# Projecting V for four heads at a time into a ten-slot ring, in a Trainium2 attention and feed-forward block

### What is the reference?

```python
# B, S, D = 4, 1024, 256; H, Dh = 16, 128; hidden width 704; all float32
x = x + attention(layernorm(x))
x = x + ffn(layernorm(x))

k = einsum('ihd,bpd->biph', W_K, x);  q and v likewise
scores = einsum('biph,biqh->biqp', k, q), causal, / sqrt(Dh)
z = einsum('biqp,biph->biqh', softmax(scores), v)
out = einsum('df,bqf->bqd', W_O, z_flat)

# ffn: weights rounded to -1, 0, 1 by their mean absolute value
hidden = sigmoid(x @ w1q.T) * (x @ w2q.T);  out = hidden @ w3q.T
```

### What was edited?

From head 4 on, V is projected for four heads at once: a unit ("VV") is one block of 128 keys by 512 columns, six matmuls of 512 columns, where it was two blocks of keys, twelve matmuls of 256. Twenty units become wide, twelve stay as they were (pairs 0 and 1, half of pairs 2 and 7). V lives in one ring of ten slots of 512 columns in place of two buffers of eight slots of 256, the V weights of two neighbouring pairs lie side by side in one tile of 512 columns, and the last head's turned probabilities move from the V buffer into `xT`. In each head the second V unit goes from behind O1 to between QK2 and O1 on PE; on DVE its eviction comes before the next head's first score maximum, and the eviction of O1 comes behind that maximum. POOL splits the weights and rounds the feed-forward pieces ahead of `turned_lo` of the head before, from head 6 on, and each rounding piece comes one head later. The issue of two feed-forward loads moves to the top of SyncE's loop, ahead of the moves of the head.

```diff
 PE_HEAD = [
 ...
-    ("QK", 1, 0), ("QK", 1, 1), ("O", -2, 0), ("QK", 1, 2), ("O", -2, 1), ("V", 0, 1),
+    ("QK", 1, 0), ("QK", 1, 1), ("O", -2, 0), ("QK", 1, 2), ("V", 0, 1), ("O", -2, 1),
 DVE_HEAD = [
-    ("S", 0, 0), ("V", -1, 1), ("S", 0, 1), ("TR", 0, 0), ...
-    ("AE", -2, 0), ("V", 0, 0), ("R", 0, 0), ("QK", 1, 0), ("QK", 1, 1), ("O", -2, 0), ("QK", 1, 2), ("O", -2, 1),
+    ("S", 0, 0), ("O", -3, 1), ("S", 0, 1), ("TR", 0, 0), ...
+    ("AE", -2, 0), ("V", 0, 0), ("R", 0, 0), ("QK", 1, 0), ("QK", 1, 1), ("O", -2, 0), ("QK", 1, 2), ("V", 0, 1),
+WIDE = NG - 3
+V_SLOTS = 10
+SPLIT_FIRST = 6
+SLOT_ORDER = (4, 5, 0, 1, 2, 3, 6, 7, 8, 9)
 def v_step(t, i):
-    return ((t + 1) // HG, i) if t % HG else (t // HG, HG + i)
+    if t < 3:
+        return ("V", 1, HG * (t - 1) + i)
+    if t == 3:
+        return ("V", 2, HG + i)
+    if t < 4 + 2 * WIDE:
+        return ("VV", (t - 4) // 2, HG * (t % 2) + i)
+    return ("V", NG - 1, HG + i)
+def v_slot(pair, kb):
+    kind, c, u = v_maker(pair, kb)
+    if kind == "VV":
+        return SLOT_ORDER[(KB // 2 * c + u) % V_SLOTS], pair % 2
...
 def w_step(t, i):
-    if t % HG == 0:
-        return ("qk_0", t // HG + 1) if i == 0 else ("o", t // HG)
-    return ("qk_1", (t + 1) // HG) if i == 0 else ("v", (t + 3) // HG)
+    if i == 0:
+        return (f"qk_{t % HG}", (t + 1) // HG if t % HG else t // HG + 1)
+    if t < 5:
+        return [("o", 0), ("v", 2), ("o", 1), ("v", 3), ("o", 2)][t]
+    if t == LAST - 1:
+        return "o", NG - 1
+    return ("v", t // HG + 1) if t % HG == 0 else ("o", (t - 1) // HG if t > 5 else NG)
...
-QUANT_SLOT = {4 + FF_FROM + n: (n // 3, n % 3) for n in range(9)}
+QUANT_SLOT = {5 + FF_FROM + n: (n // 3, n % 3) for n in range(9)}
...
-        w_v = {(k, n): sb(f"w_v_{k}_{n}", [P, DT, GW], f32r) for k in range(2) for n in HL}
+        w_v = {n: sb(f"w_v_{n}", [P, DT, 2 * GW], f32r) for n in HL}
-        v = {(b, n): sb(f"v_{b}_{n}", [P, KB, GW], f32r) for b in range(2) for n in HL}
+        v = {n: sb(f"v_{n}", [P, V_SLOTS, 2 * GW], f32r) for n in HL}
-        lastT = {n: v[0, n][:, :, :].rearrange(...) for n in HL}
+        lastT = {n: xT[n][:, :, :].rearrange(...) for n in HL}
...
# SyncE: top of the loop over heads, was its end
             for t in range(LAST):
+                if t in QUANT_SLOT and QUANT_SLOT[t] in ((0, 2), (1, 2)):
+                    n = QUANT_SLOT[t][0] + 1
+                    sp.wait_ge(ff_quant, 3 * n)
+                    load_ff(QUANT_OF[n])
                 sp.wait_ge(tr_done, s_at(t, QT))
...
# GpSimd
             for t in range(H):
+                if t >= SPLIT_FIRST:
+                    for i in range(2 * (t < LAST)):
+                        if w_step(t, i) in W_AT:
+                            split(w_step(t, i))
+                    if t in QUANT_SLOT:
+                        quantise(*QUANT_SLOT[t])
                 for n in range(QT * (t > 0)):
                     turned_lo(t - 1, n)
...
# ScalarE, eviction of a V unit
-                    if h >= 2:
-                        act.wait_ge(av_done, AV_AT["AV", HG * (h - 2) + 1, QT - 1] + 1)
+                    if v_last_reader(kind, h, i) is not None:
+                        act.wait_ge(av_done, AV_AT["AV", v_last_reader(kind, h, i), QT - 1] + 1)
...
# TensorE
+                elif kind == "VV":
+                    kb = KB - 1 - i if h % 2 else i
+                    pj_free(pe, kind, h, i)
+                    if i == 0:
+                        pe.wait_ge(w_split, W_AT["v", h + 3] + 1)
+                    product(pj_bank(kind, h, i)[:, :],
+                            [(lambda n, t=t: xT[n][:, t, kb * P:(kb + 1) * P], lambda n, t=t: w_v[n][:, t, :])
+                             for t in range(DT)]).then_inc(pj_done, 1)
...
-    nc = bacc.Bacc("TRN2", target_bir_lowering=False, num_devices=1)
+    nc = bacc.Bacc("TRN2", target_bir_lowering=False, num_devices=1, dynamic_dma_scratch_size=8192)
```

More of the change, by code:

```diff
@@ L95 @@
 DVE_HEAD = [
-    ("S", 0, 0), ("V", -1, 1), ("S", 0, 1), ("TR", 0, 0), ("TR", 0, 1), ("S", 0, 2), ("S", 0, 3), ("TR", 0, 2), ("TR", 0, 3),
-    ("AE", -2, 0), ("V", 0, 0), ("R", 0, 0), ("QK", 1, 0), ("QK", 1, 1), ("O", -2, 0), ("QK", 1, 2), ("O", -2, 1),
+    ("S", 0, 0), ("O", -3, 1), ("S", 0, 1), ("TR", 0, 0), ("TR", 0, 1), ("S", 0, 2), ("S", 0, 3), ("TR", 0, 2), ("TR", 0, 3),
+    ("AE", -2, 0), ("V", 0, 0), ("R", 0, 0), ("QK", 1, 0), ("QK", 1, 1), ("O", -2, 0), ("QK", 1, 2), ("V", 0, 1),
 ]
 DVE_AFTER = [
[1 row of a table removed]
[1 row of a table added]
     ("T", 15, 1), ("R", 15, 1), ("O", 13, 0), ("AE", 15, 0), ("O", 13, 1), ("T", 15, 2), ("AE", 14, 0), ("T", 15, 3),
@@ L138, in tile_of, with v_maker, v_last_reader @@
     return n if h == BY_HALF else QT - 1 - n
+WIDE = NG - 3
+V_SLOTS = 10
+SPLIT_FIRST = 6
+SLOT_ORDER = (4, 5, 0, 1, 2, 3, 6, 7, 8, 9)
 def v_step(t, i):
-    return ((t + 1) // HG, i) if t % HG else (t // HG, HG + i)
-def w_step(t, i):
-    if t % HG == 0:
-        return ("qk_0", t // HG + 1) if i == 0 else ("o", t // HG)
-    return ("qk_1", (t + 1) // HG) if i == 0 else ("v", (t + 3) // HG)
+    if t < 3:
[5 more added lines that the diff above has]
+    return ("V", NG - 1, HG + i)
+def v_maker(pair, kb):
+    if pair < 2 or (pair == 2 and kb >= KB // 2) or (pair == NG - 1 and kb >= KB // 2):
+        return ("V", pair, kb // 2)
+    c = pair - 2 if (pair - 2) % 2 == kb // (KB // 2) else pair - 3
+    return ("VV", c, KB - 1 - kb if c % 2 else kb)
+def v_slot(pair, kb):
+    kind, c, u = v_maker(pair, kb)
+    if kind == "VV":
+        return SLOT_ORDER[(KB // 2 * c + u) % V_SLOTS], pair % 2
+    if kb >= KB // 2 and pair in (0, NG - 1):
+        return 4 + (kb - KB // 2) // 2, kb % 2
+    return kb + (2 if kb >= KB // 2 else 0), pair % 2
+def v_last_reader(kind, c, u):
+    if kind == "VV":
+        return 2 * c + 1 + 2 * (u // 2)
+    return 2 * WIDE + 1 if c == NG - 1 else None
+def w_step(t, i):
+    if i == 0:
[5 more added lines that the diff above has]
+    return ("v", t // HG + 1) if t % HG == 0 else ("o", (t - 1) // HG if t > 5 else NG)
 def all_steps(before, head, after, extra):
@@ L157, in all_steps @@
         for kind, at, i in head:
+            if t + at < 0:
+                continue
             if kind == "V":
-                step = (kind, *v_step(t + at, i))
+                step = v_step(t + at, i)
             else:
@@ L189 @@
 DVE_STEPS = all_steps(DVE_BEFORE, DVE_HEAD, DVE_AFTER, LIMITS)
-PJ = [s for s in PE_STEPS if s[0] in ("V", "QK", "O", "T")]
+PJ = [s for s in PE_STEPS if s[0] in ("V", "VV", "QK", "O", "T")]
 PJ_AT = {s: n for n, s in enumerate(PJ)}
 AV_AT = {s: n for n, s in enumerate(s for s in PE_STEPS if s[0] == "AV")}
-HI_AT = {s: n for n, s in enumerate(s for s in ACT_STEPS if s[0] in ("V", "QK", "T"))}
+HI_AT = {s: n for n, s in enumerate(s for s in ACT_STEPS if s[0] in ("V", "VV", "QK", "T"))}
 Z_AT = {s: n for n, s in enumerate(s for s in ACT_STEPS if s[0] == "AE")}
-assert PJ == [s for s in DVE_STEPS if s[0] in ("V", "QK", "O", "T")]
-assert list(HI_AT) == [s for s in PJ if s[0] in ("V", "QK", "T")]
+assert PJ == [s for s in DVE_STEPS if s[0] in ("V", "VV", "QK", "O", "T")]
+assert list(HI_AT) == [s for s in PJ if s[0] in ("V", "VV", "QK", "T")]
 assert list(Z_AT) == [s for s in DVE_STEPS if s[0] == "AE"]
@@ L236, in build @@
         k = {n: sb(f"k_{n}", [P, S], f32r) for n in HL}
-        v = {(b, n): sb(f"v_{b}_{n}", [P, KB, GW], f32r) for b in range(2) for n in HL}
+        v = {n: sb(f"v_{n}", [P, V_SLOTS, 2 * GW], f32r) for n in HL}
         probs = [sb(f"probs_{b}", [P, PROBS_AT[QT]]) for b in range(2)]
         probsT = {n: sb(f"probsT_{n}", [P, KB, Q], f32r) for n in HL}
-        lastT = {n: v[0, n][:, :, :].rearrange("p a b -> p (a b)").rearrange("p (n q) -> p n q", q=Q) for n in HL}
+        lastT = {n: xT[n][:, :, :].rearrange("p a b -> p (a b)").rearrange("p (n q) -> p n q", q=Q) for n in HL}
         z = {(b, n): sb(f"z_{b}_{n}", [P, Q], f32r) for b in range(2) for n in HL}
@@ L371, in flat4, with w_v_of, v_heads, v_made_last @@
             return t[:, :, :, :].rearrange("p a b c -> p (a b c)")
-        def w_raw(part):
-            return raw_o[:, :] if part == "o" else raw_qkv[:, {"qk_0": slice(0, QKW), "qk_1": slice(QKW, 2 * QKW),
-                                                              "v": slice(2 * QKW, 2 * QKW + VW)}[part]]
+        def w_v_of(n, g):
+            return w_v[n][:, :, g % 2 * GW:(g % 2 + 1) * GW]
+        def v_heads(n, h, kb):
+            slot, at = v_slot(h // HG, kb)
+            at = at * GW + h % HG * DH
+            return v[n][:, slot, at:at + DH]
+        def v_made_last(pair, r):
+            return max((v_maker(pair, 2 * r + b) for b in range(2)), key=PJ_AT.get)
+        def v_made(n, kind, c, u):
+            if kind == "VV":
+                slot = SLOT_ORDER[(KB // 2 * c + u) % V_SLOTS]
+                return v[n][:, slot, :].rearrange("p (a b) -> p a b", b=GW)
```

(53 more changed lines are left out.)

### What does the profiler show before the change?

How to read it: one execution, slowest core, us unless ns; L and a number is a source line. 1 busy time by engine, 2 the same in 40 slices (tenths; PEclk the granted TensorE clock), 3 DMA queues, 4 the chain that set the end, 5 groups by cost and what they waited for, 6 DMA issues and landing times.

```text
span 286.4 us, 5266 instructions; the slowest of 8 cores (285.7 to 286.4 us)
## 1 busy us (share of the span) xinstructions
PE 280.3 (98%) x1770; PEld 254.5 (89%) x1770; DVE 217.1 (76%) x447; ACT 186.7 (65%) x363; POOL 186.3 (65%) x155
## 2 busy tenths in 40 slices
PE   7999999999999999999999999999999999999995
PEld 7878988888989898989989898989898999899995
DVE  5778798787868777787868787777868686576874
ACT  1558688677795956667667667676665756584452
POOL 3603869755738196987969696979798786481200
PEclk9999999999999999999999999999999999999999
DMA  7851666748666454545475353447352513300002
GB/s 175 220 165 38 165 136 172 173 107 227 136 183 163 127 129 108 133 103 132 116 192 166 82 143 105 119 126 196 105 129 71 128 45 95 92 2 1 0 2 73
DMA packets 19690, 34.23 MB, mean 120 GB/s; under 512 B 4624, under 2 KB 6672, under 8 KB 19664
## 3 DMA queue, kind: packets, MB, share of 16 engines
q1 hardware_dynamic: 19136, 32.79, 45.3%
q0 software_dynamic: 384, 0.98, 1.4%
q10 hardware_dynamic: 144, 0.13, 0.1%
HBM read 13.70 MB, written 0.52 MB: 50 GB/s over the span
## 4 chain that ended last, share of the span: by engine, by line
PE 85%; DVE 4%; SPq 4%; DMA 2%; ACT 2%; issue 2%; POOL 1%; DVEq 0%; POOLq 0%; ACTq 0%
PE pj L805 38%; PE scores L805 17%; PE z_bank L940 16%; PE scores L971 4%; SPq L432 4%; DMA arena<-probs 2%; PE pj L981 2%; PE z_bank L822 2%; PE pj L816 2%; PE scores L908 1%; PE z_bank L925 1%; DVE probs L749 1%; PE pj L893 1%; ACT k_hi L613 1%; PE scores L835 1%
## 5 line engine op out<-in xcount | busy, mean ns | idle before, releaser
L553 POOL TENSOR_TENSOR probsT_lo<-arena,probsT_hi 128x1024 fp32r<-128x1024 f32 (+3 forms) x60 | 92.4, 1574 | 51.6 <-ACT probsT_hi L646 51.6
L635 ACT ACTIVATE probs<-scores,neg_max 128x256 f32<-128x256 f32 (+3 forms) x60 | 47.8, 796 | 27.6 <-DVE neg_max L740 27.4
L740 DVE CUSTOM_DVE_ANT_0 scores<-scores,hidden_keys 128x256 f32<-128x256 f32 (+1 forms) x64 | 52.6, 824 | 13.2 <-PE scores L805 13.1
L749 DVE STREAM_TRANSPOSE probs<-probs 128x256 f32<-128x256 f32 (+3 forms) x60 | 50.4, 842 | 12.8 <-ACT probs L635 12.6
L646 ACT ACTIVATE probsT_hi<-arena 128x1024 fp32r<-128x1024 f32 (+3 forms) x60 | 42.4, 734 | 0.6 <-DMA arena<-probs 0.5
L621 ACT ACTIVATE v_hi<-pj 128x512 fp32r<-128x512 f32 x32 | 19.1, 598 | 28.7 <-PE pj L805 26.4
L805 PE MATMUL pj<-xT_hi,w_qk_hi 128*128 128x512 f32 x90 | 35.5, 394 | 0.1
L805 PE MATMUL pj<-xT_lo,w_qk_hi 128*128 128x512 f32 x90 | 35.3, 393 | 0.0
L940 PE MATMUL z_bank<-probsT_lo,v_hi 128*128 128x64 f32 (+3 forms) x112 | 35.2, 315 | 0.0
L940 PE MATMUL z_bank<-probsT_hi,v_lo 128*128 128x64 f32 (+3 forms) x112 | 35.2, 314 | 0.0
L805 PE MATMUL scores<-k_hi,q_hi 128*128 128x512 f32 (+1 forms) x96 | 34.8, 362 | 0.4 <-ACT probs L635 0.3
(11 more groups left out here) (124 smaller groups left out, 702.2 us busy)
## 6 DMA issues: line engine op xcount, KB each, us to landing
arena<-probs SPq DMA_DIRECT2D x228, 80.0 KB, 2.1
raw_qkv<-wqkv SPq DMA_DIRECT2D x24, 256.0 KB, 3.5
raw_ff<-w SPq DMA_DIRECT2D x3, 704.0 KB, 6.8
raw_o<-wo SPq DMA_DIRECT2D x8, 256.0 KB, 3.6
raw_ff<-w SPq DMA_DIRECT2D x2, 640.0 KB, 5.8
arena<-xk SPq DMA_DIRECT2D x4, 256.0 KB, 4.5
arena<-probs POOLq DMA_DIRECT2D x12, 80.0 KB, 2.8
stream<-xq SPq DMA_DIRECT2D x1, 512.0 KB, 5.6
```

Source lines behind the costliest of these rows:

```text
L553: gp.tensor_tensor(turned_probs("lo", r), cells_of(turned[h % 2], r), turned_probs("hi", r).bitcast(f32), ALU.subtract).then_inc(pl_done, 1)
L635: sc.activation(cells_of(probs[h % 2][:, :], i), by_cell(src), ACT.Exp, bias=neg_max[:, h, i:i + 1], scale=-1.0, accum_out=row).then_inc(s ...
L740: ve.tensor_tensor_reduce(out=tile, in0=tile, in1=hidden_keys[:, S - keys_of(i):], scale=1.0, scalar=LARGEST, op0=ALU.add, op1=ALU.min, ac ...
L749: ve.transpose(own, own).then_inc(tr_done, 1)
```

### How long did it take before?

| what | value |
|---|---|
| time, median of 3 runs | 288.64 us (288.19 to 305.84) |
| the profiled execution's own time | 288.23 us |
| its span on the slowest core | 286.4 us (cores: 285.7 to 286.4) |
| granted TensorE clock, all cores | 0.999 to 1.0 of full speed |
| PE busy | 280.3 us (98% of the span), 1770 matmuls |
| PE weight loads busy | 254.5 us (89%) |
| DVE / ACT / POOL busy | 217.1 (76%) / 186.7 (65%) / 186.3 us (65%) |
| chain of waits, share of PE | 85% |
| all waits of PE, the longest | 1.7 us, at the start, for the identity matrix |

### What was expected?

The prediction took PE to bound the kernel where the change acts. From 288.6 us it took off 1.0 for the wide V units and put back 0.2 for small waits: 287.8 us, range 286.5 to 289.6.

### Did it help?

About level: a run takes 0.31% more time than it did.

The changed kernel is slower by 0.3%: the ratio to the kernel before is 1.0031, with a 95% interval of 1.0019 to 1.0043. Over nine runs each, the medians are 289.28 us (of five runs) against 288.36 us (of four). The forecast was 287.8 us, with a range of 286.5 to 289.6: the measured time lies in that range, but the kernel became slower where it was to become faster.

What follows compares the result with a forecast made beforehand.

Steps and rivals of the forecast that it cites:

- PE bounds the stretch, so only its stream or a gap in it counts: In the stretch of one whole head, PE is busy for all 16.00 us at full clock and other engines wait.
- Twenty wide V units save 0.05 us each, 1.0 us: On PE, six matmuls of 512 columns replace twelve of 256, saving about 0.05 us per V unit, about 1.0 us altogether.
- The new order is close to neutral; small waits of 0.2 us: Moving V1's and O1's evictions on DVE costs little; PE stays closed, with perhaps 0.2 us of small waits.
- DVE's wait of 0.35 us ahead of S0's maximum: DVE already waits 0.35 us before the next head's first maximum, by which V1's eviction has to end.
- POOL has room for the earlier splits, and the V weights are there in time: POOL's 2.30 us gap between rounding and lo parts of the probabilities fits earlier splitting; V weights should arrive before V0.
- The two feed-forward loads ahead of the moves stall PE: Strongest opposing case: late turned probabilities hold ACT, delaying QK1's eviction and stalling PE; 2.30 us twice, about 292 us.

### Why was the prediction wrong?

The main cause of the measured outcome is the order on DVE. V1's eviction ahead of S0's maximum and O1's longer eviction ahead of S1's start S1's maximum 0.40 us later; its exponentials had 0.39 us to spare before S3 needed the PSUM banks of S1's scores; S2 and S3 then take 2.60 us in place of 2.43 in twelve heads, 2.0 us in all (scores 56.17 to 58.19 us). With the new order alone, V still at 256 columns, the kernel took 290.24 us, 1.0065 of before; with only O1's eviction moved behind S1's maximum in the changed kernel it took 287.54 us, 0.9963.

Point by point:

- **PE bounds the stretch, so only its stream or a gap in it counts.** Right. PE's units from start to start account for 0.8 of the 1.0 us by which core 0's span grew.
- **Twenty wide V units save 0.05 us each, 1.0 us.** Right in kind, somewhat small. The V units gave 1.17 us: V0 went from 1.42 to 1.38 us, and V1, which the forecast did not read, from 1.44 to 1.36. The K and Q units behind them gave another 0.2 to 0.3 (2.75 to 2.72 us for QK0 with QK1); why stays open. The Trainium skill, in "TensorE: Matmul & The Clock Gate", section "Back-to-back issue gap", gives an isolated gap of N / 2.4 + 2.5 ns at the full clock. From that the estimate is 2.5 ns for each of the 120 matmuls that went, 0.3 us in all; the trace shows more than that, 1.17 us, with about 0.24 us for two matmuls of 256 columns and 0.23 us for one of 512.
- **The new order is close to neutral; small waits of 0.2 us.** This is the step that failed. It asked who reads the results of the two evictions, and found nobody near. It did not ask what stands behind them on DVE, where a maximum waits, behind that the exponentials, and behind those S3's bank. It also took DVE's wait of 0.35 us ahead of S0's maximum as room; V1's eviction used all of it and 0.23 us more, since it starts only when ACT has made its hi part. The order also gave something: at an early head the first half of AV fell from 1.82 to 1.35 us, with the wide units and without them.
- **POOL has room for the earlier splits, and the V weights are there in time.** Right for V: PE never waited for its weights. The output weights were not looked at. The new order of the weights puts their last load one head later: it was issued at 230.94 us in place of 216.75, behind two heads' moves, and ACT stood 2.93 us for it. The earlier place of the splits on POOL, for which the forecast saw room, carried this wait on: the lo parts of head 13's probabilities now stand behind the split and a rounding piece, and PE lost about 0.6 us. With that load issued ahead of the moves the changed kernel took 288.84 us, 1.0014 of before. The old order on POOL with the late load was not run, so how much of the 0.6 us it would have saved is open.
- **The two feed-forward loads ahead of the moves stall PE.** This was named as the strongest way to a slower kernel, with 292 us. It did not happen. At the second of those heads the moves began at 193.05 us in place of 191.15 (core 0), 1.7 us later in their head, and neither ACT nor PE stood for them; ACT's only wait for moved probabilities on this core is 0.67 us at an early head, where it was 0.68 before. The harm from SyncE's queue came from another load, behind the moves and not ahead of them.

With both losses mended the same wide units took 286.47 us, 0.9935 of before.

### What carries over to other kernels?

When an instruction is moved on an in-order engine, follow what stands behind it, not only what reads its result: here 0.40 us on an engine that was 75% busy used up the 0.39 us that the busiest one had to spare, in twelve heads. Before moving, write down that spare time for each step that the bound engine waits for (end of the releaser against start of the waiter), and compare with the sum of what is put ahead of it. And where a load's place in a queue changes, look at what the queue issues before it.

### What did the runs show of the hardware?

- A wait too short for a row of its own cost more than its length here. S3's first matmul starts 0.06 us late and the second follows after 0.33 us in place of 0.24, so a miss of 0.06 us costs PE about 0.17 us once the matmuls around it are counted. PE's busy time counts it as work: the first matmul is printed with 0.50 us in place of 0.40.
- Issuing DMAs takes time in order: 16 moves of 80 KB took 9.78 us of SyncE's queue, 0.61 us each, and 32 of them, with the wait for the next head's probabilities between, 25.55 us. The Trainium skill, in "DMA: Bandwidth & Descriptors", section "Issuing engines are not separate DMA queues", calls the sequencer's time to start a DMA "usually small relative to the DMA itself"; here it is 0.61 us beside 2.1 us from issue to landing, so not small, and a load behind the moves waited for all of them.
- The wait for a late load grew when another wait went: ACT stood 2.60 to 3.18 us for the last output weights over the cores of the changed kernel, and 3.52 to 3.79 us with O1's eviction moved behind S1's maximum, since ACT then came to them earlier in its head (2.83 us after the start of S0 of head 14 in place of 3.48).
